# Reordering the first stage of a two-layer Perceiver kernel: mask product and one filler moved up, a weight load split in halves

## The diff under test

The mask product is taken out from between K and Q and put directly behind the turn of x, and one filler product (512 columns) follows it; then come K and Q as before. The load of x_wqr and x_wkr is split by partitions: partitions 0 to 63 of both stay ahead of b_win, partitions 64 to 127 go behind it, and `fold_keys` waits for the half that it reads. Two loads of the first rope part now count on one semaphore, and one semaphore is renamed.

```diff
-W = dict(start=9, xT=3, a_xT=2, ...
+W = dict(start=9, xT=3, a_xT=1, ...
...
-            load("rope0", rope_sb[:, :, :, :], dram["rope"][:, :, part, :])
+            load("ctx0", rope_sb[:, :, :, :], dram["rope"][:, :, part, :])
...
-            load("wr", x_wqr[:, :, :], dram["x_wqr"])
-            load("wr", x_wkr[:, :, :], dram["x_wkr"])
+            load("wr_first", x_wqr[0:S, :, :], dram["x_wqr"][0:S, :, :])
+            load("wr_first", x_wkr[0:S, :, :], dram["x_wkr"][0:S, :, :])
             load("bw", b_win[:, :, :], dram["b_win"])
+            load("wr", x_wqr[S:2 * S, :, :], dram["x_wqr"][S:2 * S, :, :])
+            load("wr", x_wkr[S:2 * S, :, :], dram["x_wkr"][S:2 * S, :, :])
...
-            sp.wait_ge(ev("b_done"), 1)
+            sp.wait_ge(ev("res_done"), 1)
...
-                loaded(pe, "wr")
+                loaded(pe, "wr" if hh else "wr_first")
...
             turn_x("a", nrm, "a")
+            mask_scores("a")
+            keep_warm(W["a_xT"], 7)
             loaded(pe, "awkv")
             for c in range(DC):
                 ins = pe.matmul(bank(1, S, c * S), a_wkv[:, c * P:(c + 1) * P], a_ctx[:, 0, :],
                                 start=True, stop=True)
             ins.then_inc(ev("a_k_psum"), 1)
-            mask_scores("a")
             loaded(pe, "awq")
```

More of the change, by code:

```diff
@@ L196, in variances @@
     return NORMS.index(t) + 1 + (t != "a")
-W = dict(start=9, xT=3, a_xT=2, a_softmax=6, a_probs=2, a_o=2, a_oT=2, a_out=2, b_norm=2, b_gate=1, c_norm=1, c_xT=2,
+W = dict(start=9, xT=3, a_xT=1, a_softmax=6, a_probs=2, a_o=2, a_oT=2, a_out=2, b_norm=2, b_gate=1, c_norm=1, c_xT=2,
          max=0, d_norm=0, max_row=1, e_norm=2, e_xT=2, e_softmax=5, e_probs=1, e_o=2, e_oT=2, f_norm=7)
-LOADS = dict(x=1, cst=1, cst_late=1, awkv=2, awq=1, awo=1, b=3, bw=1, bwo=1, cgu_first=1, lora=3, cgu=1, cdown=1, ctx0=1,
-             rope0=1, wr=2, wo=2, wo_late=2, wo_twice=2, wq=1, kcq=1, wq_late=1, kcq_late=1, late=2, small=3, ew=2, fgu=2, fgu_late=1, fdown=6)
+LOADS = dict(x=1, cst=1, cst_late=1, awkv=2, awq=1, awo=1, b=3, bw=1, bwo=1, cgu_first=1, lora=3, cgu=1, cdown=1, ctx0=2,
+             wr_first=2, wr=2, wo=2, wo_late=2, wo_twice=2, wq=1, kcq=1, wq_late=1, kcq_late=1, late=2, small=3, ew=2, fgu=2, fgu_late=1, fdown=6)
 GU_EARLY = 5
@@ L509, in _ @@
             loaded(pool, "ctx0")
-            loaded(pool, "rope0")
             pool.tensor_tensor(kv[:, part, 0:L].rearrange("p t (f e) -> p t f e", e=2),
@@ L848, in rope_sin @@
                     loaded(dve, "ctx0")
-                    loaded(dve, "rope0")
                 dve.tensor_tensor(
@@ L1013, in _ @@
             dve.wait_ge(ev("b_out"), 1)
-            add_columns(0).then_inc(ev("b_done"), 1)
-            dve.wait_ge(ev("b_done"), 1)
+            add_columns(0).then_inc(ev("res_done"), 1)
+            dve.wait_ge(ev("res_done"), 1)
             norm("c", res[:, :], nrm[:, :])
```

## What the kernel has to compute

```python
def layer0(x, ctx):                      # x 64x256, ctx 6272x64
    x = x + xattn(norm(x), ctx[:64])     # stage a: 16 heads, causal mask, softmax
    x = gated_block(x)                   # stage b: W_in, sigmoid gates, W_out
    return x + moe8(norm(x))             # stage c: 8 experts, two with low-rank parts
def xattn(q, kv):
    qp = q @ Wq.T
    k, v = split(kv @ Wkv_expand.T)
    scores = where(causal, qh @ kh.T / sqrt(HD), min)
    return softmax(scores) @ vh @ Wout.T
def layer1(x, ctx):
    q  = hidden_q @ Wq -> w_kc_q -> rope -> W_qr     # stage d: 16 heads
    kr = rope(ctx) @ W_kr                            # W_qr and W_kr are folded into one
    out = softmax(q . kr) @ ctx -> w_kc_kv -> Wo     # w_kc_kv and Wo are folded as well
    ...                                              # stages e, f
```

## Where the time went without the edit

| what | value |
|---|---|
| time before, median of 3 runs | 249.37 us (248.84 to 249.62) |
| the profiled execution's own time | 249.68 us |
| span in the profile | 247.9 us |
| TensorE matmul busy | 238.6 us (96%) |
| VectorE / ScalarE / GpSimd busy | 166.7 / 105.3 / 98.6 us |
| granted TensorE clock in the profile | 1.00 of full speed in every slice |
| chain that ended last | PE 77%, DVE 17%, ACT 3%, issue 2%, POOL 1% |

### One profiled run, no edit

The page is one execution under the profiler, slowest core; times in us unless marked ns, Lnnn a source line. Parts: engine busy times, 40 slices in busy tenths (PEclk is TensorE's granted clock), DMA queues, the critical chain, the costliest instruction groups (busy, mean ns, idle before and its releaser), DMA issues.

```text
span 247.9 us, 3814 instructions
## 1 busy us (share of the span) xinstructions
PE 238.6 (96%) x1401; PEld 138.2 (56%) x1401; DVE 166.7 (67%) x360; ACT 105.3 (42%) x201; POOL 98.6 (40%) x94
## 2 busy tenths in 40 slices
PE   8999999999988999999999999999999999999994
PEld 3457745588876475555647473564455435554452
DVE  2456784577889878899769691983854475876432
ACT  2135364657882244344525271563266431133310
POOL 1041000048153987448697888462363310010000
PEclk9999999999999999999999999999999999999999
DMA  6999999971051000069996000000000009000000
GB/s 198 342 414 408 430 410 411 406 314 34 3 139 31 3 0 1 1 241 435 300 221 149 3 0 0 1 3 0 0 1 0 3 0 341 8 3 0 0 3 11
DMA packets 9121, 32.64 MB, mean 132 GB/s; under 512 B 1296, under 2 KB 3024, under 8 KB 7824
## 3 DMA queue, kind: packets, MB, share of 16 engines
q1 hardware_dynamic: 8592, 32.23, 36.5%
q10 hardware_dynamic: 512, 0.18, 0.3%
HBM read 31.29 MB, written 0.07 MB: 127 GB/s over the span
## 4 chain that ended last, share of the span: by engine, by line
PE 77%; DVE 17%; ACT 3%; issue 2%; POOL 1%; DVEq 0%
PE ps L1679 18%; DVE key_max L1126 11%; PE ps L1663 8%; PE ps L1669 7%; PE ps L1645 5%; PE ps L1315 5%; PE ps L1830 4%; PE ps L1491 3%; PE ps L1848 2%; PE ps L1513 2%; PE ps L1552 2%; PE ps L1612 2%; PE ps L1572 2%; PE ps L1703 2%; PE ps L1349 1%
## 5 line engine op out<-in xcount | busy, mean ns | idle before, releaser
L1126 DVE TENSOR_REDUCE key_max<-ps 128x1 f32<-128x484 f32 (+3 forms) x104 | 61.2, 653 | 13.8 <-PE ps L1645 13.3
L753 ACT ACTIVATE probs<-ps 128x512 f32<-128x512 f32 x66 | 36.7, 607 | 49.4 <-PE ps L1669 48.3
L549 POOL TENSOR_TENSOR den_pool<-den_pool,probs 128x512 f32<-128x512 f32 x33 | 42.2, 1279 | 24.1 <-ACT probs L753 20.6
L1663 PE MATMUL ps<-q_hh,keys 128*128 128x512 f32 x98 | 40.3, 413 | 0.2 <-ACT probs L753 0.2
L1645 PE MATMUL ps<-keys,q_hh 128*128 128x484 f32 (+3 forms) x104 | 39.5, 421 | 0.9 <-DVE key_max L1126 0.2
L1669 PE MATMUL ps<-q_lm,keys 66*128 66x512 f32 x98 | 38.6, 398 | 0.4 <-DVE q_lm L1174 0.4
L1679 PE MATMUL ps<-probs,kv 128*64 128x512 f32 x132 | 35.7, 599 | 0.0
L549 POOL TENSOR_TENSOR den_pool<-den_pool,probs_more 128x512 f32<-128x512 f32 x21 | 27.2, 1294 | 11.5 <-ACT probs_more L753 9.3
L1645 PEld LDWEIGHTS ps<-keys,q_hh 128*128 128x128 f32 x104 | 19.1, 189 | 14.9 <-DVE key_max L1126 9.5
L1663 PEld LDWEIGHTS ps<-q_hh,keys 128*128 128x128 f32 x98 | 18.4, 188 | 14.3 <-issue 5.7
L753 ACT ACTIVATE probs_more<-ps 128x512 f32<-128x512 f32 x32 | 18.0, 607 | 17.7 <-PE ps L1669 17.0
(11 more groups left out here) (277 smaller groups left out, 333.6 us busy)
## 6 DMA issues: line engine op xcount, KB each, us to landing
l_gu<-c_gu SPq DMA_DIRECT2D x2, 2048.0 KB, 19.9
l_gu<-f_gu SPq DMA_DIRECT2D x1, 3072.0 KB, 12.7
l_gu<-f_gu SPq DMA_DIRECT2D x1, 2112.0 KB, 7.7
l_down<-c_down SPq DMA_DIRECT2D x1, 2048.0 KB, 26.4
x_wo<-x_wo SPq DMA_DIRECT2D x2, 1024.0 KB, 21.1
x_wq<-x_wq SPq DMA_DIRECT2D x2, 1024.0 KB, 24.0
x_kcq<-x_kcq SPq DMA_DIRECT2D x2, 768.0 KB, 22.5
l_down<-f_down SPq DMA_DIRECT2D x2, 768.0 KB, 17.1
```

Source lines behind the costliest of these rows:

```text
L549: pool.tensor_tensor(acc, acc, probs_of(UNIT_BASE[u] + t), ALU.add).then_inc(ev(done), 1)
L753: act.activation(probs_of(n), bank(SCORE_BANK[n % 3], GQ), ACT.Exp).then_inc(ev("probs"), 1)
L1126: dve.tensor_reduce(key_max[:, UNIT_GROUP[u], j, k:k + 1], bank(MAX_BANK[n % 3], b - a), AX, ALU.max).then_inc(ev("key_max"), 1)
L1663: pe.matmul(bank(SCORE_BANK[n % 3], GQ), keys[:, at_k:at_k + P], q_hh[:, g * GQ:(g + 1) * GQ], start=True, stop=False)
```

## Expected

The prediction took the front to be bound by order and rate of TensorE's products. A front about 2 us earlier, limited to 0.95 us by the late rope, gave 249.37 - 0.95 = 248.4 us, between 247.3 and 249.7.

## Timing with the edit

The edit cost 1.4% of the run time.

| | median | runs | range |
|---|---|---|---|
| before | 249.11 us | 4 | 248.58 to 249.62 |
| after | 252.81 us | 4 | 252.14 to 253.07 |

The ratio is 1.0145, with a 95% interval of 1.0114 to 1.0176: the change makes the kernel slower by about 3.6 us. The profiled execution of after took 252.14 us (span 250.3), 2.46 us more than the profiled one of before. It was the quickest of its four, so that the last microsecond or so of the loss is in executions of which no trace was kept. Medians in this document are over all executions of a kernel, while a ratio leaves out those that took over 1.5% longer than the kernel's quickest.

What follows compares the result with a forecast made beforehand.

Steps and rivals of the forecast that it cites:

- The split load lets the first fold and b_win keep up: At the front's fold weights and b_win: loading in halves lets both keep pace with a front ending about 2 us earlier.
- the strongest way to the other side: In the saturated queue: 64-partition halves load slower, late rope slips a microsecond or more, about 250.3 us; chance of slower 0.11.
- the clock then rises before the scores: TensorE's front: clock reaches 2.4 GHz before the four score products, cutting them from 2.04 to about 1.0 us; likelier than not.
- the moved products bring the rise: Behind the opening fillers: mask and filler, two 512-column products replacing narrow 64-column ones, were to raise the clock early.
- at odds with the products' times: TensorE's front: fillers at 0.33, then 0.215 us each imply 1.2, then 2.4 GHz from about 13.3 us, despite granted 1.00.
- only about 0.95 us can pass the late rope: At the late rope: table lands at 50.07 us, VectorE starts on it at 51.03, so only about 0.95 us is gained.

## Review

### Why the prediction was wrong

The prediction forecast 248.4 us, about 1 us faster; the change took 252.81 us and made the kernel 3.6 us slower. The main cause: while loads that write 64 of the 128 partitions were under way, the queue moved about 200 GB/s where it otherwise moved 410, with the DMA engines just as busy, and all that stood behind them came later. The split loads alone, with TensorE's old order, took 253.09 us, a ratio of 1.0144 to before (1.0101 to 1.0187); the whole change gave 1.0145. TensorE's new order alone gave 0.9992 (0.9953 to 1.0031). With x_wqr and x_wkr cut by heads, all partitions in every part, the four loads gave 1.0016 (0.9978 to 1.0053); cut by partitions at the same place 1.0077 (1.0035 to 1.0120).

The Trainium skill, page "SBUF — State Buffer", section "Door 1: The DMA port swizzle", states that partitions 0 to 63 reach only 8 of the 16 ports that DMA writes through, and gives 196 GB/s for them against 328 for all 128, for a transfer of 1 MiB. The traces agree in direction, and at the slow rate in size: 178 to 225 GB/s in the slow stretches of the kernel after, against 392 to 434 at the same time in the kernel before, where the full rate is higher than the page's.

Point by point:

- "The split load lets the first fold and b_win keep up" (the fold is TensorE's product of x_wqr and x_wkr) is the step that failed: the forecast's sum put the price of the split at nothing. Half of the bytes at half of the rate is hardly sooner there: x_wkr's first half landed at 16.7 us, the whole at 17.0 before, and b_win at 7.55 + 12.8 = 20.4 instead of 19.5. The first fold, ready 2.8 us earlier, waited 1.30 us for that half. The lower rate then held up the later loads, the late rope table by 3.3 us and x_wo by 3.4.
- The slower half loads did stand in the prediction, as the strongest way to the other side, at 250.3 us and a chance of slower of 0.11. Mechanism and route were right: the queue, the late rope table, then the key turn (TensorE's turn of the late keys that this table makes). The delay was mis-sized. The table was to slip by "a microsecond or more"; but in before VectorE left it lying for 0.96 us, so that a microsecond would have cost nothing, and 250.3 us, 0.9 above before, needs a slip of 1.9. It slipped by 3.3 (53.40 against 50.07), and the key turn by 2.5. A megabyte at half the rate is 2.5 us more by arithmetic alone (5.0 at 200 GB/s less 2.5 at 410). The route is also not the only one: with the fold's weights cut by partitions at their old place, the table's slip of 1.4 us cost nothing in the profile, and the fold's wait of 1.28 us for x_wkr did. The page "DMA: Bandwidth & Descriptors" of the Trainium skill, section "Rules for kernel authors", advises one 128-partition transfer rather than two to partition halves; with the split loads alone, going against it cost 1.4%.
- That "the clock then rises before the scores" came true, and the front ended 2.8 us earlier at the fold. But the reason, that the moved products bring the rise, was not shown, and it may have been luck. With the order changed, the clock rose once during the opening fillers (nine in 3.44 us, ahead of anything that was moved) and once at the mask (0.47 us). With the old order it rose between 13.2 and 13.5 us in three profiles, while in two others the mask took 0.39 us, so it had risen by then. The moment differs between executions of one order. The trace's record of the granted clock begins with that rise (13.23 us in before, 3.77 in after, 5.67 with the order alone), so the 1.00 that the views give for the time ahead of it, which the prediction found at odds with the products' times, is no measurement.
- That of an earlier front only about 0.95 us can pass the late rope held, and less passed. With TensorE's new order alone, the front reached the fold early, idled 1.16 us for x_wkr, ran at half clock for some microseconds behind that, and the profiled span was 0.5 us shorter (247.4 against 247.9). By the times, the difference lies within the interval.

Open: how much of the loss belongs to the place behind b_win. By the ratios the cut at the old place cost 0.8% and the cut with the second half moved 1.4%, with intervals that overlap slightly; by the medians they cost 3.1 and 3.6 us. Nor is it shown which of the two late transfers, rope table or x_wo, holds up the key turn in an execution that wasn't profiled: in the profile of after, the work behind them is ready within 0.3 us of each other (63.07 and 63.30 us). And the profiled executions, of after 2.5 us and of the split loads alone 1.4 us above that of before, were the quickest of their kernels; where the slower ones lost the rest of 3.6 us is not shown.

### What to carry to other kernels

Cut a load along the free dimension, not by partitions, wherever the queue is full: here the half that was issued first landed only 0.3 us before the whole had, and what stood behind it paid. Before you credit an earlier front, read when each later transfer lands and how long its consumer already leaves it lying; here 1 us of slack stood between the queue and the end. Read GB/s and the DMA busy share side by side, since the busy share alone stayed at 1.0 at half the rate.

### What the runs showed that was not expected

- A transfer that stands ahead can land later when the one behind it is cut. With only b_win cut by partitions, x_wkr, whole and issued before it, landed 13.0 us after its issue instead of 10.4.
- The granted clock fell to 0.50 after a short idle time of TensorE, but not after every one. With TensorE's new order alone it idled from 15.65 to 16.81 us and read 0.50 from 20 to 22 us; with the whole change it idled from 15.4 to 16.7 and read 0.50 from 18 to 24 us. With the fold's weights cut by partitions at their old place, it read 0.50 from 10 to 12 us behind an idle time of 1.42 us, and 1.00 throughout from 13 us on, although TensorE waited 1.28 us ahead of 19.44.
